# Finer first loads and a new ramp order in a graph layer followed by a 30-step scan

**Trace summary.** How to read it: one execution, slowest core, us unless ns; L and a number is a source line. 1 busy time by engine, 2 the same in 40 slices (tenths; PEclk the granted TensorE clock), 3 DMA queues, 4 the chain that set the end, 5 groups by cost and what they waited for, 6 DMA issues and landing times.

```text
span 160.8 us, 3454 instructions; the slowest of 8 cores (159.2 to 160.8 us)
## 1 busy us (share of the span) xinstructions
PE 139.5 (87%) x1108; PEld 112.4 (70%) x1108; DVE 145.5 (90%) x505; ACT 138.4 (86%) x448; POOL 103.1 (64%) x193
## 2 busy tenths in 40 slices
PE   6999999779888888889888888888888899888881
PEld 2379899669766666667776777666667777767760
DVE  2789997687999999999999999999999999999993
ACT  3378234388999999999999999999999999999980
POOL 1303114636777777777788777777777777877771
PEclk9999999977999999999999999999999999999999
DMA  2993000000000000000000000000000000000003
GB/s 64 278 286 144 2 0 4 0 2 0 0 0 6 0 2 0 4 0 2 0 4 0 0 2 0 4 0 2 0 4 0 0 2 0 4 2 0 2 4 130
DMA packets 2709, 3.84 MB, mean 24 GB/s; under 512 B 385, under 2 KB 1538, under 8 KB 2690
## 3 DMA queue, kind: packets, MB, share of 16 engines
q1 hardware_dynamic: 2688, 3.61, 7.4%
q10 hardware_dynamic: 2, 0.00, 0.0%
HBM read 3.08 MB, written 0.52 MB: 22 GB/s over the span
## 4 chain that ended last, share of the span: by engine, by line
ACT 73%; PE 13%; DVE 4%; DMA 3%; POOL 2%; SPq 1%; issue 1%; POOLq 0%; DVEq 0%
ACT v L445 23%; ACT tanh_out L434 22%; ACT vT L450 19%; ACT psum L439 8%; PE psum L322 6%; DMA adj_in<-adj_t 3%; PE psum L332 3%; PE psum L357 2%; POOL rstd L268 1%; POOL rstd L281 1%; PE psum L347 1%; DVE u L632 1%; DVE h L561 1%; DVE stats L492 1%; DVE psum L645 1%
## 5 line engine op out<-in xcount | busy, mean ns | idle before, releaser
L281 POOL TENSOR_TENSOR rstd<-var,minus_half 128x2 f32<-128x2 f32 x120 | 84.0, 700 | 12.8 <-DVE var L651 5.5
L357 PE MATMUL psum<-w,vT 128*128 128x128 f32 x480 | 65.0, 279 | 0.3 <-ACT vT L450 0.3
L357 PEld LDWEIGHTS psum<-w,vT 128*128 128x128 f32 x480 | 60.1, 196 | 0.7 <-ACT vT L450 0.5
L632 DVE SCALAR_TENSOR_TENSOR u<-tanh_out,psum 128x256 f32<-128x256 f32 x116 | 47.8, 412 | 4.6 <-ACT tanh_out L434 0.7
L492 DVE BATCH_NORM_STATS2 stats<-v 128x6 f32<-128x256 f32 x120 | 50.7, 422 | 0.5 <-ACT v L445 0.5
L445 ACT ACTIVATE v<-u 128x256 f32<-128x256 f32 x120 | 49.5, 413 | 1.7 <-DVE u L632 1.7
L450 ACT ACTIVATE vT<-psum 128x256 f32<-128x256 f32 x120 | 44.8, 374 | 1.2 <-PE psum L347 1.1
L434 ACT ACTIVATE tanh_out<-psum 128x256 f32<-128x256 f32 x116 | 44.3, 382 | 0.3 <-PE psum L370 0.3
L645 DVE TENSOR_TENSOR psum<-psum,rstd 128x128 f32<-128x128 f32 x120 | 42.4, 354 | 0.3 <-POOL rstd L281 0.3
L347 PE MATMUL psum<-consts,u 128*128 128x128 f32 x240 | 42.6, 280 | 0.0
L373 PE MATMUL psum<-bias,ones 128*128 128x256 bf16 x60 | 17.1, 285 | 13.8 <-DVE psum L645 12.9
(11 more groups left out here) (47 smaller groups left out, 83.9 us busy)
## 6 DMA issues: line engine op xcount, KB each, us to landing
adj_in<-adj_t SPq DMA_DIRECT2D x8, 256.0 KB, 6.4
x<-x SPq DMA_DIRECT2D x4, 128.0 KB, 4.6
out<-x SPq DMA_DIRECT2D x4, 128.0 KB, 1.9
wg<-gnn_weight SPq DMA_DIRECT2D x1, 256.0 KB, 6.7
consts<-columns SPq DMA_DIRECT2D x1, 193.0 KB, 6.5
bias<-part SPq DMA_DIRECT2D x3, 0.2 KB, 1.7
ffn_bias<-rows ACTq DMA_DIRECT2D x1, 0.5 KB
```

The source lines that it names most:

```text
L281: nc.gpsimd.tensor_tensor(rstd[:, c], var[:, c], minus_half[:, 0:TPC], ALU.pow)\
L357: last = nc.tensor.matmul(h_ps[c][:, t, :], vT[:, c, t, :], w2[:, :], start=(own_banks or t == 0), stop=(own_banks or t == TPC - 1))
L632: nc.vector.scalar_tensor_tensor(out=u[:, c], in0=tanh_out[:, c], scalar=TANH_SHARE, in1=h0[:, c] if step == 0 else h_ps[c], op0=ALU.mult, ...
```

**Starting point.**

| | before |
|---|---|
| time, median of 3 runs | 163.09 us |
| profiled execution, time | 162.68 us |
| profiled execution, span of the slowest core | 160.8 us |
| ScalarE busy in the span | 138.4 us (86%) |
| VectorE busy in the span | 145.5 us (90%) |
| TensorE matmul busy in the span | 139.5 us (87%) |
| ScalarE busy from 18 to 22, 22 to 26, 26 to 30 us | 1.84, 1.28, 2.42 us of 4 |
| ScalarE busy from 30 to 34, 34 to 38, 38 to 42 us | 2.01, 3.37, 3.81 us of 4 |
| ScalarE busy from 70 to 150 us | 80.00 us of 80 |
| granted TensorE clock from 34 to 38 us, as a share | 0.57 |
| TensorE matmul busy from 10 to 26 us | 16.00 us of 16 |

**Task.**

```python
def gnn(x, relation, weight, bias):            # R = 4
    masks = (relation[None] == rel_ids[:, None, None, None]).astype(x.dtype)
    h = jnp.einsum('rbnm,bmd->rbnd', masks, x)
    y = jnp.einsum('rbnd,rdo->bno', h, weight)
    return y + bias

def step(h, _):                                # run 30 times
    h = h + 0.01 * jnp.tanh(h)
    h = h * jax.nn.sigmoid(h)
    h = _layernorm(h, ln_w, ln_b)
    h = jnp.einsum('bsc,dc->bsd', h, W) + b
    return (h, None)

x = x + gnn(_layernorm(x), adj, gnn_weight, gnn_bias)
x = x + scan(step, _layernorm(x), length=30)
```

**Patch.** Chunk 0's adjacency is loaded, converted and compared in four tiles instead of two halves, and graph 0's high and low parts are written by tiles. TensorE sums chunk 0 tile by tile over all four relations. The ramp lists of the engines are written in another order, and steps 0 and 1 of the scan (for some chunks the beginning of step 2) are written out in them; ORDER itself is the same. Cut to its core:

```diff
 DONE = {
-    "tanh": (1, 1, 1, 0), "u": (1, 1, 1, 0), "silu": (1, 1, 1, 0), "stats": (1, 1, 1, 0), ...
+    "act": {"tanh": (3, 3, 2, 2), "silu": (3, 2, 2, 2), "silu_T": (2, 2, 2, 2), "scale": (2, 0, 2, 0)},
+    "dve": {"u": (3, 3, 2, 2), "stats": (3, 2, 2, 2), "var": (0, 2, 0, 2), "scale": (2, 2, 2, 2)},
+    "pe": {"turn": (3, 3, 2, 2), "product": (2, 2, 2, 2), "bias": (2, 2, 2, 2)},
+    "pool": {"var": (2, 0, 2, 0), "rstd": (2, 2, 2, 2)},
 }
...
+            load_x(0, 0)
+            load_adj_tile(0)
+            load_x(0, 1)
+            for i in range(1, T):
+                load_adj_tile(i)
             for half in range(HALVES):
-                load_x(0, half)
-            for c in range(CPB):
-                for half in range(HALVES):
-                    load_adj(c, half)
+                load_adj(1, half)
...
+            def sum_tile(i):
+                for r in range(R):
+                    pe.wait_ge(s_masks[0], i * R + r + 1)
+                    if r == 0:
+                        pe.wait_ge(s_hi, i + 1)
+                    nc.tensor.matmul(hT_ps[r], x_hi[:, 0, i, :], masks[:, 0, r, i, :], start=(i == 0), stop=False)
+                pe.wait_ge(s_lo, i + 1)
+                for r in range(R):
+                    last = nc.tensor.matmul(hT_ps[r], x_lo[:, 0, i, :], masks[:, 0, r, i, :],
+                                            start=False, stop=(i == T - 1))
...
# TensorE's list
-            for half in range(HALVES):
-                for r in range(R):
-                    sum_masks(0, r, [half])
-            for r in range(R):
-                sum_masks(1, r, range(HALVES))
...
-            sum_masks(3, 0, range(HALVES))
-            for r in range(R):
-                times_weights(2, r)
-            for r in range(1, R):
-                sum_masks(3, r, range(HALVES))
-            for r in range(R):
-                times_weights(3, r)
+            sum_tile(0)
+            sum_tile(1)
+            sum_tile(2)
+            sum_tile(3)
+            sum_masks(1, 0)
...
+            times_weights(2, 3)
+            sum_masks(3, 0)
...
+            times_weights(3, 3)
+            step_turn(0, 0)
+            step_turn(1, 0)
+            step_turn(2, 0)
+            step_product(0, 0)
+            step_product(1, 0)
+            step_bias(0, 0)
...
# ScalarE's list
             step_tanh(2, 0)
+            step_silu(1, 0)
             copy_h(3, 3)
+            step_silu(0, 0)
             step_silu(2, 0)
+            step_silu_T(0, 0)
+            step_silu_T(1, 0)
+            step_scale(0, 0)
+            step_silu_T(2, 0)
+            step_tanh(0, 1)
+            step_tanh(3, 0)
+            step_silu(0, 1)
...
# VectorE's list
-            compare(0, 0, [0, 1])
-            normalise_x(0, 1)
-            compare(0, 0, [2, 3])
-            split_x(0, 1)
-            compare(0, 1)
+            compare_tile(0)
+            low_part(1)
+            compare_tile(1)
+            normalise_x(0, 1)
+            compare_tile(2)
+            low_part(2)
+            low_part(3)
+            compare_tile(3)
```

More of the change, by code:

```diff
@@ L45 @@
 DONE = {
-    "tanh": (1, 1, 1, 0), "u": (1, 1, 1, 0), "silu": (1, 1, 1, 0), "stats": (1, 1, 1, 0), "var": (1, 1, 1, 0),
-    "rstd": (1, 1, 1, 0), "turn": (0, 0, 0, 0), "silu_T": (0, 0, 0, 0), "product": (0, 0, 0, 0),
-    "scale": (0, 0, 0, 0), "bias": (0, 0, 0, 0),
+    "act": {"tanh": (3, 3, 2, 2), "silu": (3, 2, 2, 2), "silu_T": (2, 2, 2, 2), "scale": (2, 0, 2, 0)},
+    "dve": {"u": (3, 3, 2, 2), "stats": (3, 2, 2, 2), "var": (0, 2, 0, 2), "scale": (2, 2, 2, 2)},
+    "pe": {"turn": (3, 3, 2, 2), "product": (2, 2, 2, 2), "bias": (2, 2, 2, 2)},
+    "pool": {"var": (2, 0, 2, 0), "rstd": (2, 2, 2, 2)},
 }
@@ L153, in build @@
         s_x = [sems(f"s_x{b}", HALVES) for b in range(B)]
-        s_adj = [sems(f"s_adj{c}_", HALVES) for c in range(C)]
+        s_adj = [sems(f"s_adj{c}_", HALVES if c else T) for c in range(C)]
         s_consts = sem("s_consts")
@@ L213, in run_scan @@
                     step = n - behind
-                    if DONE[name][c] <= step < N_ITERS + (name == "u"):
+                    if DONE[engine][name][c] <= step < N_ITERS + (name == "u"):
                         stages[name](c, step)
@@ L227, in load_adj, with load_adj_tile @@
                 sp.dma_start(adj_in[:, c, own], adj_t[c, half]).then_inc(s_adj[c][half], 16)
+            def load_adj_tile(i):
+                sp.dma_start(adj_in[:, 0, i], adj_t[0, i // HT, :, i % HT]).then_inc(s_adj[0][i], 16)
+            load_x(0, 0)
[3 more added lines that the diff above has]
+                load_adj_tile(i)
             for half in range(HALVES):
-                load_x(0, half)
-            for c in range(CPB):
-                for half in range(HALVES):
-                    load_adj(c, half)
+                load_adj(1, half)
             for half in range(HALVES):
@@ L255, in _, with graph_rstd1 @@
             pool.wait_ge(s_const, 1)
-            def graph_rstd1(b):
-                for half in range(HALVES):
[L260 to L263, removed]
+            def graph_rstd1(b, half):
+                own = slice(half * HT, (half + 1) * HT)
+                pool.wait_ge(s_var1, b * HALVES + half + 1)
+                nc.gpsimd.tensor_tensor(rstd1[:, b, own], var1[:, b, own], minus_half[:, 0:HT], ALU.pow)\
+                    .then_inc(s_rstd1, 1)
             def graph_rstd2(c):
@@ L269, in graph_rstd2 @@
                     .then_inc(s_rstd2, 1)
-            for b in range(B):
-                graph_rstd1(b)
             def step_var(c, step):
@@ L282, in step_rstd @@
                     .then_inc(s_scalable[c], 1)
+            graph_rstd1(0, 0)
+            graph_rstd1(0, 1)
+            graph_rstd1(1, 0)
+            graph_rstd1(1, 1)
             graph_rstd2(0)
             graph_rstd2(1)
+            graph_rstd2(2)
+            step_rstd(1, 0)
             step_var(0, 0)
             step_rstd(0, 0)
-            graph_rstd2(2)
-            step_rstd(1, 0)
+            graph_rstd2(3)
             step_var(2, 0)
             step_rstd(2, 0)
-            graph_rstd2(3)
+            step_rstd(3, 0)
+            step_var(0, 1)
+            step_rstd(0, 1)
+            step_rstd(1, 1)
+            step_var(2, 1)
+            step_rstd(2, 1)
+            step_rstd(3, 1)
             run_scan("pool", {"var": step_var, "rstd": step_rstd})
@@ L302, in prepare_w2, with sum_masks @@
                 nc.tensor.matmul(wlnb_ps, ln_col[:, 1:2], wT, start=True, stop=True).then_inc(s_prep_pe, 1)
-            def sum_masks(c, r, halves):
+            def sum_tile(i):
[8 more added lines that the diff above has]
+                                            start=False, stop=(i == T - 1))
+                    if i == T - 1:
+                        last.then_inc(s_h_sum[0], 1)
+            def sum_masks(c, r):
                 b = c // CPB
-                for half in halves:
-                    if half == 0 and c >= 1:
+                for half in range(HALVES):
+                    if half == 0:
                         pe.wait_ge(s_hT[c - 1], r + 1)
@@ L319, in sum_masks @@
                     for part_of_x, written in ((x_hi, s_hi), (x_lo, s_lo)):
-                        pe.wait_ge(written, b * HALVES + half + 1)
+                        pe.wait_ge(written, T + half + 1 if b else HT * (half + 1))
                         for i in range(half * HT, (half + 1) * HT):
@@ L324, in sum_masks @@
                                                     stop=(i == T - 1 and part_of_x is x_lo))
-                if half == HALVES - 1:
-                    last.then_inc(s_h_sum[c], 1)
+                last.then_inc(s_h_sum[c], 1)
             def times_weights(c, r):
                 pe.wait_ge(s_hT[c], r + 1)
+                if c == 0 and r == 0:
+                    pe.wait_ge(s_wg, 16)
                 for t in range(TPC):
@@ L377, in _ @@
             keep_clock(WARM_UP)
-            for half in range(HALVES):
-                for r in range(R):
-                    sum_masks(0, r, [half])
-            for r in range(R):
-                sum_masks(1, r, range(HALVES))
-            pe.wait_ge(s_wg, 16)
-            for r in range(R):
-                times_weights(0, r)
-            prepare_w2()
-            for r in range(R):
-                sum_masks(2, r, range(HALVES))
-            for r in range(R):
-                times_weights(1, r)
@@ L391, in _ @@
-            sum_masks(3, 0, range(HALVES))
-            for r in range(R):
-                times_weights(2, r)
-            for r in range(1, R):
-                sum_masks(3, r, range(HALVES))
-            for r in range(R):
-                times_weights(3, r)
+            sum_tile(0)
[3 more added lines that the diff above has]
+            sum_masks(1, 0)
+            sum_masks(1, 1)
+            sum_masks(1, 2)
+            times_weights(0, 0)
+            sum_masks(1, 3)
@@ new lines, in _ @@
+            times_weights(0, 1)
+            times_weights(0, 2)
```

(190 more changed lines are left out.)

**Predicted.** ScalarE has no gap from about 42 us, so only idle time before it counts, with TensorE unbroken from 10 to 26 us. Front 0.5 + first tanh 1.4 + smaller gaps 0.3 = 2.2 us off 163.09: 160.9 us, between 159.2 and 162.7.

**Effect.** Faster: a run takes 0.79% less time than it did.

The change took the kernel from 163.0 us to 161.38 us (medians of 8 runs each). The ratio is 0.9921 with a 95% interval of 0.9903 to 0.9939, so it is faster by 1.3 us (1.0 to 1.6). In a second measurement on another chip the changed kernel took 161.40 us, ratio 0.9903 (0.9865 to 0.9942). Ratios compare undisturbed runs alone, so the medians of before that go with the experiments can lie above what a ratio implies.

The account below looks back on a forecast made before the run.

Parts of the forecast that it names:

- The start of the scan: ScalarE's waits as the scan begins: the new list fills them, 1.4 us at chunk 3's first tanh plus 0.3 us elsewhere.
- the 1.72 us wait at chunk 3's first tanh: ScalarE at the scan's start: three instructions of about 0.33 us and an earlier chunk 3 fill most, gaining 1.4 us.
- smaller gaps: ScalarE idle 0.59, 0.26 and 0.37 us at three other places near the scan's start; 0.3 us of it gained.
- The new waits: Waits that a strict order brings at the scan's start, set against the 0.3 us from smaller gaps; no separate size.
- The front: Chunk 0's sums on TensorE, by tiles: 0.9 us gained, 0.4 us given back by VectorE, leaving 0.5 us.
- waiting with 8 sums for the last load instead of 16: TensorE's chunk 0 sums: by tiles only the last tile's 8 wait for the last load, worth 0.9 us.
- VectorE's smaller instructions: VectorE in the front: twice as many compares of half the size, with smaller low parts, cost an estimated 0.4 us.
- The way to the other side: Chunk 0's late silu makes a serial chain and finer compares overload VectorE: 1.5 us lost together, 164.6 us.

**Why the prediction was right or wrong.**

The direction and the range held: 160.9 us was forecast, between 159.2 and 162.7, and 161.38 us was measured. The size was too large, 2.2 us forecast and 1.3 us (1.0 to 1.6) measured, and the largest part of what was measured is not in the sum at all. That the two came as near to each other is in part luck: two terms that came out too large, by 1.1 and up to 0.5 us, were partly made up for by 0.8 us that the sum left out.

**What the forecast left out: the main cause.** In the profile before, TensorE's granted clock was 0.57 from 34 to 38 us on the slowest core. The forecast had this number in its table and used it nowhere. Read over all eight cores it is the main cause: in that execution cores 5 and 6 went to the lower level, 1.2 GHz, after TensorE had stood idle for 1.71 us ahead of the scan's first bias, and from the scan's first transpose to ScalarE's last scale they took 127.3 us where the six others took 126.3. The time is that of the slowest core, so these two set it. Other executions show the loss on other cores, but 31 of the 33 that the ratios rest on have at least one core with a mean clock of 0.990 or less over its span, where cores that kept the clock have 0.993 or more. In the changed kernel no core fell in any of 14. Twelve useless matmuls put into that gap of the kernel before, with nothing else changed, kept the clock at 1.00 on all cores from 30 to 42 us of the profiled execution and brought 162.30 us, ratio 0.9922 (0.9882 to 0.9961), though ScalarE's wait of 1.73 us stayed; in two of its ten executions one core still had a mean clock of 0.988. With the new ramp and the old start of the scan, two cores fell again in the profile, at least one in nine executions of ten, and the kernel took 163.18 us. A fallen clock costs its core 1.0 us. In the profiled execution it cost the kernel 0.77 us, since the latest of the other cores ended at 155.82 us and the slowest at 156.59.

The Trainium skill, page "TensorE: Matmul & The Clock Gate", section "What's actually happening", says that "the default state is throttled, and activity releases the throttle", with the two levels that these rows show. By that rule a filled gap should keep the higher level, and the profile with the twelve matmuls agrees: 1.00 on eight cores of eight.

**The start of the scan: right mechanism, too large.** The forecast was 1.4 us from the 1.72 us wait at chunk 3's first tanh, and 0.3 us from smaller gaps. The wait did go, and what was put ahead of it filled it. But at a full clock the stretch from the first transpose to ScalarE's last scale shrank only from 126.3 to 125.75 us, by 0.6 us, since a strict order brought waits of its own in that stretch: 0.53 us on TensorE's product and 0.26 us, in two places instead of one, on VectorE's u. And one of the smaller gaps, 0.37 us at 35.78 us on the slowest core, belonged to the fallen clock: on the cores that kept it ScalarE had no gap from 34 us on. With the clock kept at 1.00 in both, the old start of the scan and the new one were 0.64 us apart (162.04 and 161.40 us). So this term of 1.7 us measured 0.6 us. The new waits had been named and taken as covered; that was where it was mis-sized.

**The front: 0.5 us forecast, not settled.** The forecast was 0.9 us for waiting with 8 sums for the last load instead of 16, less 0.4 us for VectorE's smaller instructions. Chunk 0's sums do end 0.7 us earlier, but little of it is passed on: chunk 1's sums start only 0.1 us earlier, in the mean of the cores. By tiles all four relations of chunk 0 end together, so chunk 1's first sum has to wait for a copy that, in the old order, was made while chunk 0's other sums still ran. And on three cores of eight TensorE waits 1.05, 0.95 and 0.40 us more, for a cause that the forecast did not look for: two more loads stand in the queue ahead of chunk 1's second half, which is converted from 10.4 us on where the wait is longest, and ScalarE's copies of chunk 0 stand behind that conversion. The front, up to the scan's first transpose, came to 29.21 us in the mean against 29.24, and to 29.81 us at its latest against 29.50. Against the changed kernel with the old front (161.95 us, ratio 0.9905, interval 0.9863 to 0.9946) the runs don't tell a gain from none; a kernel with the old loads and the work by tiles was 0.37 us ahead of it. The profiles from that one chip leave a hint: the front there was 29.29 us in the mean with the new front and the old start of the scan, and 29.52 and 29.58 us in the two kernels with the old front, the kernel before with its gap filled and the changed kernel with the old front. That is one profile of each, and cores scatter by a microsecond. Those two are also the ones in which a core still lost the clock at times though the gap at the scan's start was closed, in five executions of twenty, against none of 26 with the new front (18 of these on another chip). A share of up to 0.5 us is possible and none was shown.

**The way to the other side** was that chunk 0's late silu makes a serial chain at the start and VectorE is overloaded, 164.6 us. Neither was seen: from the scan's first transpose on no wait of ScalarE exceeds 0.53 us, and VectorE even stands idle for 0.74 us in the front, behind the late load.

**The sum again**, for the latest end in the profiled executions: 0.77 us for the clock and 0.57 us for the order (126.34 less 125.77 us, the means at a full clock) make 1.34 us; from the latest end of before, 156.59 us, that leads to 155.25 us. The changed kernel ended at 155.64 and, the second time, at 155.36 us, 0.4 and 0.1 us later, which is less than the front scatters from core to core. The times on one chip say much the same: new front, old start of the scan and a filled gap were worth 0.9 us against the kernel before (ratio 0.9946, 0.9927 to 0.9964), the new order of the scan's start 0.64 us more, and the whole change 1.6 us (ratio 0.9903, 0.9865 to 0.9942). So the measured gain is accounted for by the clock and the order, with the front within its scatter.

**What to carry to other kernels.**

Look at the granted clock of every core, stage by stage, before adding up waits: where the time is the slowest core's, a clock that falls on any one or two of eight sets it, and it need not be the same cores the next time. The page of one core doesn't tell what the fall costs; the same stretch on a core that kept the clock does. A wait of one engine can cost through another: what made this reorder worth most was not that ScalarE's gap closed but that TensorE's did. When a strict order fills the longest wait, take off what the new order makes its own instructions wait for; here 1.7 us on paper were 0.6 us.

**What the runs showed of the hardware.**

A gap of 1.71 us was followed by a fall of TensorE's clock on two cores, 5 and 6, and not on six others with the same gap and the same busy time (2.20 of 4 us on cores 3 and 5 alike). In a second kernel with that gap (new ramp, old start of the scan) the profile shows cores 5 and 6 again, but the mean clocks of the other executions show that this is chance: one to six of the eight cores, not the same ones each time, have the low mean in 31 of 33 executions of the kernel before. When it comes differs as well. In the kernel before it came while TensorE worked again (core 6: 1.00 from 33 to 34 us, 0.50 from 35 to 37 us, and 1.00 again from 38 us on); in the second kernel core 5 had 0.50 already from 33.00 to 33.10 us, just before the gap ended. What decides on which cores it falls isn't known; it wasn't tried.

Loading the same 512 KB in four pieces instead of two moved the issue of chunk 1's second half, the second load behind them, to 4.00 us, about 0.9 us later, as each issue takes the queue's engine about 0.43 us. That load's arrival then differed by over a microsecond between cores of one chip: its conversion starts at 10.41 us on core 0, behind a wait for it, and on core 4 both halves are converted by 9.74 us.
